# The first scan in whole steps of 1024 tokens, the second image's scores in one PSUM bank

**Trace summary.** The page is one execution under the profiler, slowest core; times in us unless marked ns, Lnnn a source line. Parts: engine busy times, 40 slices in busy tenths (PEclk is TensorE's granted clock), DMA queues, the critical chain, the costliest instruction groups (busy, mean ns, idle before and its releaser), DMA issues. The chain is left out here.

```text
span 1308.5 us, 11870 instructions; the slowest of 8 cores (1295.1 to 1308.5 us)
## 1 busy us (share of the span) xinstructions
PE 1068.4 (82%) x3731; PEld 347.6 (27%) x3731; DVE 1054.2 (81%) x1179; ACT 532.9 (41%) x761; POOL 765.6 (59%) x413
## 2 busy tenths in 40 slices
PE   5999999849999997697779999466657656869999
PEld 2332223312122221122224355011111101324454
DVE  1777673479899888899877886899999999577886
ACT  1245454346566554365501533333333333301532
POOL 1000000169999889897433760999999999003850
PEclk9999999959999999789999999678899999989999
DMA  6000000598897986565640000999899761000000
GB/s 177 1 1 13 13 10 17 142 261 244 197 209 171 223 195 153 148 173 136 185 137 1 1 1 19 207 234 230 195 250 231 176 171 30 1 0 1 1 1 25
DMA packets 46862, 149.80 MB, mean 114 GB/s; under 512 B 9232, under 2 KB 10000, under 8 KB 46672
## 3 DMA queue, kind: packets, MB, share of 16 engines
q1 hardware_dynamic: 41712, 146.03, 44.9%
q10 hardware_dynamic: 5088, 3.02, 1.0%
HBM read 129.00 MB, written 18.40 MB: 113 GB/s over the span
## 5 line engine op out<-in xcount | busy, mean ns | idle before, releaser
L1566 POOL TENSOR_TENSOR arena<-arena 128x1024 f32<-128x1024 f32 x192 | 447.6, 2361 | 51.7 <-POOLq L2334 33.6
L1266 PE MATMUL ps<-arena,later_pack 128*32 128x512 f32 x768 | 349.7, 661 | 133.6 <-POOL arena L1582 56.3
L1412 ACT ACTIVATE ps<-arena,later_pack 128x512 f32<-128x512 f32 (+1 forms) x288 | 234.1, 834 | 312.9 <-DVE arena L1496 253.4
L1482 DVE TENSOR_TENSOR_SCAN ps<-ps,arena 128x512 f32<-128x512 f32 (+1 forms) x185 | 300.5, 1637 | 10.6 <-ACT ps L1412 4.7
L1266 PEld LDWEIGHTS ps<-arena,later_pack 128*32 128x32 f32 x768 | 71.3, 118 | 404.7 <-issue 319.4
L1482 DVE TENSOR_TENSOR_SCAN arena<-ps,arena 128x512 f32<-128x512 f32 (+1 forms) x103 | 156.0, 1515 | 22.7 <-ACT ps L1412 10.9
L1068 DVE TENSOR_REDUCE arena<-ps 128x1 bf16<-128x512 f32 x192 | 124.4, 687 | 48.1 <-PE ps L768 47.3
L1582 POOL TENSOR_TENSOR arena<-arena 128x1024 f32<-128x1024 f32 x65 | 153.3, 2359 | 15.4 <-DVE arena L1482 15.4
L1496 DVE TENSOR_TENSOR arena<-ps,arena 128x512 f32<-128x512 f32 (+1 forms) x185 | 156.2, 871 | 0.0
L1005 ACT ACTIVATE arena<-ps 128x512 f32<-128x512 f32 x192 | 103.9, 593 | 90.1 <-PE ps L808 89.7
L808 PE MATMUL ps<-arena 64*128 64x512 f32 x384 | 112.4, 630 | 24.4 <-ACT arena L1005 17.1
(11 more groups left out here) (197 smaller groups left out, 1255.3 us busy)
## 6 DMA issues: line engine op xcount, KB each, us to landing
arena<-scan_dt SPq DMA_DIRECT2D x96, 512.0 KB, 5.9
arena<-scan_dtu SPq DMA_DIRECT2D x96, 512.0 KB, 7.9
arena<-scan_bc SPq DMA_DIRECT2D x32, 512.0 KB, 10.8
scan_dt<-arena SPq DMA_DIRECT2D x8, 512.0 KB, 10.1
scan_dtu<-arena SPq DMA_DIRECT2D x8, 512.0 KB, 7.5
scan_dt<-arena SPq DMA_DIRECT2D x8, 256.0 KB, 9.8
scan_dtu<-arena SPq DMA_DIRECT2D x8, 256.0 KB, 5.1
XN<-arena SPq DMA_DIRECT2D x24, 64.0 KB, 2.2
```

Source lines behind the costliest of these rows:

```text
L1266: mm = nc.tensor.matmul(ps[3][32 * q:32 * q + 32, HALF * h:HALF * h + HALF], sel_y[:, r, :], step[:, i % NBUF, HALF * h:HALF * h + HALF], ...
L1412: nc.scalar.activation(decay_place(i, p, last), dt_slots[i // 2 % dt_ring][:, cols], ACT.Exp, scale=v_na[:, at:at + 1]).then_inc(m_da, 1)
L1482: nc.vector.tensor_tensor_scan(h, rate[:, way], h_in[:, o], first if p else 0.0, ALU.mult, ALU.add).then_inc(m_h, 1)
L1566: pool.tensor_tensor(step[:, i % NBUF, :], du_slots[i // 2 % du_ring], Bb[2 * (k // 2) + f], ALU.mult).then_inc(m_bu, 1)
```

**Starting point.**

- time, median of 3: 1312.35 us (1311.14 to 1312.68)
- profiled execution's own time: 1310.33 us
- its span, slowest core: 1308.5 us
- busy over the span: PE 1068.4, DVE 1054.2, ACT 532.9, POOL 765.6 us
- first scan, with image 1's attention: about 270 to 640 us of the span
- image 0's attention and set-up: before it

**Task.**

```python
# block 1: attention
qkv = einsum('bnc,oc->bno', xt, qkv_w)            # 6 heads, d = 32, n = 1024
attn = softmax(einsum('bhnd,bhmd->bhnm', q, k) * SCALE)
out = einsum('bhnm,bhmd->bhnd', attn, v)          # then the projection, + bias
x = x + out
# block 2: selective scan, 4 directions, 192 channels, 16 states, 1024 tokens
def step(h, inp):
    dtt, ut, bt, ct = inp
    dA = exp(dtt[..., None] * A)                  # the decay
    h = h * dA + (dtt * ut)[..., None] * bt[:, :, None, :]
    y = einsum('bkdn,bkn->bkd', h, ct)
    return (h, y)
# then a layer norm over channels, GELU, x = x + y
# block 3: depthwise conv, top-k mask;  block 4: chunked scan (not touched)
```

**Patch.** In the first scan `cuts` becomes 1: decay, scan and product take 1024 tokens each, and there are two decay places of 1024 tokens (ps[2] and ps[1]) in place of three of 512. That leaves banks 0 and 1 for image 1's attention, so all its scores go through bank 0 and its sums through bank 1. A plan's tables now go by head: head e of a unit has a slot of its own, spaced by 5/4 of a slot, where a pair had 5/2. A score matmul waits until the exp of the head before has read bank 0; between the two heads' scores stands the sum of the head before. For image 0's attention (`p.whole`) both heads keep one slot.

```diff
--- before.py
+++ after.py
@@ -461,8 +461,9 @@
                         i += 1
                 assert i == 2 * PAIRS * 32
                 p.max_rows = {24: 0, 38: 1, 48: 2, 60: 3, 66: 4, 81: 5}
-                p.unit = [28 + u for u in range(16 * PAIRS)]
+                p.unit = [28 + i // 2 for i in range(32 * PAIRS)]
                 p.exp_lag = 0
+                p.sums_bank = 2
                 p.dt_apart, p.dt_clamp, p.dt_exp, p.dt_banks = 2, 1, 2, (0, 2, 1)
                 p.dt_max = 4
                 p.stored, p.spread, p.scaled = 2, 3, 5
@@ -477,8 +478,9 @@
                 p.source_norm = 2
             else:
                 p.norm, p.project, p.values, p.rough, p.max_rows = {}, {}, {}, {}, {}
-                p.unit = [3 + 5 * u // 2 for u in range(16 * PAIRS)]
+                p.unit = [3 + 5 * i // 4 for i in range(32 * PAIRS)]
                 p.exp_lag = 1
+                p.sums_bank = 1
                 p.dt_apart, p.dt_clamp, p.dt_exp, p.dt_banks = 4, 4, 5, (0,)
                 p.stored, p.spread, p.scaled = 6, 9, 12
                 p.sums_at, p.square_at, p.mean_at, p.var_at, p.rstd_at, p.normed_at = 6, 8, 9, 11, 12, 14
@@ -486,15 +488,20 @@
                 p.first_dt = 24
 
                 p.copied = 2
-                p.out_banks, p.low_banks = (0, 1, 2, 0), (0, 1, 2, 0)
+                p.out_banks, p.low_banks = (0, 1, 0, 1), (0, 1, 0, 1)
                 p.first_half = [132, 133]
                 p.out = 138
                 p.source_norm = 0
-            p.units = {hs: (u // 16, u % 16) for u, hs in enumerate(p.unit)}
-            p.exps = {hs + p.exp_lag: unit for hs, unit in p.units.items()}
-
-            p.summed = {hs: (u // 16, u % 16) for u, hs in enumerate(p.unit[1:] + [p.unit[-1] + 2])}
-            p.sums = {hs + 1: (t, k // 8) for hs, (t, k) in p.summed.items() if k % 8 == 7}
+            p.units, p.exps, p.summed, p.sums = {}, {}, {}, {}
+            both = 2 if p.whole else 1
+            for i, hs in enumerate(p.unit):
+                unit = (i // 32, i // 2 % 16, i % 2)
+                after = p.unit[i + both] if i + both < len(p.unit) else p.unit[-1] + 2
+                p.units.setdefault(hs, []).append(unit)
+                p.exps.setdefault(hs + p.exp_lag, []).append(unit)
+                p.summed.setdefault(after, []).append(unit)
+                if i % 16 == 15:
+                    p.sums[after + 1] = (i // 32, i // 16 % 2)
             p.out_at = p.first_half + [p.out, p.out + 1]
             p.lowered = [p.out + i for i in p.lowered_at]
             p.dt_at = [p.out + p.first_dt + p.dt_apart * u for u in range(6)]
@@ -540,7 +547,7 @@
 
 
         def score_bank(p, u, e):
-            return bank((4 if p.whole and u % 2 else 0) + e)
+            return bank((4 if u % 2 else 0) + e if p.whole else 0)
 
 
         def begun(of, hs):
@@ -792,36 +799,37 @@
 
 
 
-            def scores(t, k):
+            def scores(t, k, e):
                 m, j = k // 8, k % 8
                 u = 16 * t + k
-                if k == 0 and p.whole:
+                if k + e == 0 and p.whole:
                     pe.wait_ge(a_rc, 4 * (t + 1))
                     pe.wait_ge(a_vc, 4)
-                if u == 1 and p.whole:
+                if u == 1 and e == 0 and p.whole:
                     pe.wait_ge(a_qkc, copies_of(15))
-                free = u - 1 if p.whole else u
-                if free > 0:
-                    pe.wait_ge(a_e, 2 * free)
-                for e in range(2):
-                    own = rows_of_pair(e)
-                    nc.tensor.matmul(score_bank(p, u, e), KK[own, t, Q * j:Q * j + Q], QQ[own, t, HALF * m:HALF * m + HALF],
-                                     start=True, stop=True).then_inc(a_st, 1)
-
-
-
-            def head_sums(t, k):
+                free = 2 * (u - 1) if p.whole else 2 * u + e
+                if free > 0 and not (p.whole and e):
+                    pe.wait_ge(a_e, free)
+                own = rows_of_pair(e)
+                nc.tensor.matmul(score_bank(p, u, e), KK[own, t, Q * j:Q * j + Q], QQ[own, t, HALF * m:HALF * m + HALF],
+                                 start=True, stop=True).then_inc(a_st, 1)
+
+
+
+            def head_sums(t, k, e):
                 j, u = k % 8, 16 * t + k
-                pe.wait_ge(a_e, 2 * u + 2)
-                if u == 0:
-                    if p.whole:
-                        pe.wait_ge(a_one, 2)
-                elif j == 0:
-                    pe.wait_ge(a_oc, u // 8)
-                for e in range(2):
-                    mm = nc.tensor.matmul(bank(2)[64 * e:64 * e + 64, :], V[:, j, 2 * t + e, :],
-                                          PT[:, 2 * (u % 2) + e, :], start=(j == 0), stop=(j == 7))
-                mm.then_inc(a_pv, 1)
+                if not (p.whole and e):
+                    pe.wait_ge(a_e, 2 * u + (2 if p.whole else e + 1))
+                if e == 0:
+                    if u == 0:
+                        if p.whole:
+                            pe.wait_ge(a_one, 2)
+                    elif j == 0:
+                        pe.wait_ge(a_oc, u // 8)
+                mm = nc.tensor.matmul(bank(p.sums_bank)[64 * e:64 * e + 64, :], V[:, j, 2 * t + e, :],
+                                      PT[:, 2 * (u % 2) + e, :], start=(j == 0), stop=(j == 7))
+                if e:
+                    mm.then_inc(a_pv, 1)
 
 
             def project_out(m, o):
@@ -830,7 +838,7 @@
                 if p.whole:
                     pe.wait_ge(*((a_rc, 20), (a_x, 1), (a_e, 96), (a_e, 96))[2 * m + o])
                 else:
-                    pe.wait_ge(*((a_e, 96), (a_e, 96), (a_oc, 6), (a_x, 1))[2 * m + o])
+                    pe.wait_ge(*((a_e, 96), (a_oc, 6), (a_x, 1), (a_x, 2))[2 * m + o])
                 for c, kk in enumerate(CT):
 
                     mm = nc.tensor.matmul(bank(p.out_banks[2 * m + o]), w_p[0:kk, c, 128 * o:128 * o + 128],
@@ -896,11 +904,11 @@
                     del to_come[:1]
                 if hs in p.max_rows:
                     max_rows(p.max_rows[hs])
-                if hs in p.units:
-                    scores(*p.units[hs])
+                for unit in p.units.get(hs, ()):
+                    scores(*unit)
                 roughs(to_come[:1])
-                if hs in p.summed:
-                    head_sums(*p.summed[hs])
+                for unit in p.summed.get(hs, ()):
+                    head_sums(*unit)
                 roughs(to_come[1:])
                 if p.whole and hs == p.out:
                     keep_clock(6, bank(7))
@@ -973,7 +981,7 @@
                     if w > 0:
                         act.wait_ge(a_u, 32 * w)
                         act.wait_ge(a_dl, 32 * w)
-                    nc.scalar.activation(OC[:, :], bank(2), ACT.Copy).then_inc(a_oc, 1)
+                    nc.scalar.activation(OC[:, :], bank(p.sums_bank), ACT.Copy).then_inc(a_oc, 1)
 
 
                 if hs - 1 in p.sums:
@@ -995,15 +1003,13 @@
                         rows, c = rows_of_head(2 * t + e)
                         act.dma_start(RDB[rows, c, HALF * m:HALF * m + HALF],
                                       den_d[2 * t + m, e:e + 1, :].to_broadcast([DH, HALF])).then_inc(a_rl, 16)
-                if hs in p.exps:
-                    t, k = p.exps[hs]
+                for t, k, e in p.exps.get(hs, ()):
                     u = 16 * t + k
-                    if u >= 2:
+                    if u >= 2 and e == 0:
                         act.wait_ge(a_pv, u - 1)
-                    for e in range(2):
-                        act.wait_ge(a_st, 2 * u + e + 1)
-                        nc.scalar.activation(PT[:, 2 * (u % 2) + e, :], score_bank(p, u, e), ACT.Exp,
-                                             scale=DH ** -0.5).then_inc(a_e, 1)
+                    act.wait_ge(a_st, 2 * u + e + 1)
+                    nc.scalar.activation(PT[:, 2 * (u % 2) + e, :], score_bank(p, u, e), ACT.Exp,
+                                         scale=DH ** -0.5).then_inc(a_e, 1)
                 for e in range(2):
                     if hs - 1 - e in p.max_rows:
                         pair = p.max_rows[hs - 1 - e]
@@ -1204,7 +1210,7 @@
 
 
         def cuts(last):
-            return 1 if last else 2
+            return 1
 
 
         def pieces(k, last):
@@ -1232,12 +1238,13 @@
 
 
 
-        PLACES = 3
+        def places(last):
+            return 3 if last else 2
 
 
         def decay_place(i, p, last):
-            d = cuts(last) * i + p
-            return (ps[2], ps[1], ps[0])[d % PLACES][:, :] if last else bank((4, 5, 3)[d % PLACES])
+            return (ps[2], ps[1], ps[0])[i % places(last)][:, :]
+
 
         def local(k, last):
 
@@ -1401,8 +1408,8 @@
                     act.wait_ge(p_dt, 32 * b + 32)
                 if i // 2 >= 2 and p == 0:
                     act.wait_ge(m_dtl[i // 2 % dt_ring], 16 * block_loads(i // 2, dt_ring))
-                if d >= PLACES:
```

(13 more changed lines are left out.)

**Predicted.** TensorE was taken as the limit while image 1's attention runs inside the first scan. The sum was 1312 + 77 (pairs) - 20 (overlap) + 3 (waits) - 10 (last third), about 1362 us, range 1335 to 1392.

**Effect.** The kernel now needs 7.3% more time.

| | before | after |
|---|---|---|
| time, median | 1312.51 us | 1406.33 us |
| range of the runs | 1311.14 to 1315.79 | 1405.65 to 1407.96 |
| span of the profiled execution, slowest core | 1308.5 us | 1404.6 us |
| DVE busy over the span | 1054.2 us | 1038.7 us |
| PE busy over the span | 1068.4 us | 1166.3 us |

The ratio after to before is 1.0732, 95% interval 1.0704 to 1.0760: 94 us slower. Forecast was 1362 us with a range of 1335 to 1392. The direction was right, the size was too small by 44 us.

What follows compares the result with a forecast made beforehand.

Steps and rivals of the forecast that it cites:

- The main cause: Image 1's attention, first scan: a head sum between a pair's two scores ends their running side by side, adding 77 us.
- TensorE is the limit in that stretch: First scan with image 1's attention: TensorE bounds the time, busy 50.00 of 50 us from 350 to 400 us.
- A pair goes from 2.07 to 3.68 us: Image 1's scores and head sums: four records in turn take 1.84 us; 1.61 us more for each of 48 pairs.
- 20 us back by overlap of head sums and selection sums: TensorE, image 1's attention: some head sums beside selection sums in other columns may overlap them, 20 us allowed back.
- The selection sums themselves: TensorE, first scan: a step's four records run one behind the other, 0.46 us each, 1.84 us a step.
- A few us of waits: Image 1's scores: each score's wait for the exp before it may add a few us, 3 in the sum.
- 10 us gained in the last third of the scan: First scan, last third, TensorE busy 42.99 of 50 us: some 35 steps gain about 0.3 us each, 10 us.
- Whole steps in the stretch with the attention: VectorE's scan of 1024 saves 0.23 us a step, but this buys nothing while TensorE limits.
- The other way that I named: First scan: heads still run side by side, 96 steps gain 0.3 us each, ending near 1285 us; chance of faster 0.06.

**Why the prediction missed the size.**

Two stretches of the first scan are meant below. The stretch with the attention runs from VectorE's first scan to image 1's last exp, the last stretch from there to the last product with C.

**The main cause, and it was forecast.** The change puts another matmul between the two heads' scores, and between their sums. Before, the two scores of a pair used 64 rows of the array each and ran side by side, and the two sums used 64 columns each and did the same. With only the order changed in the kernel before (heads in turn, two score banks, scan in halves) the stretch with image 1's attention went from 216.1 to 314.2 us and the kernel to 1408.19 us. The changed kernel took 1406.33. With the work of a pair put back to 2.11 us in the changed kernel, by leaving half of the score and sum matmuls out, it took 1307.26 us, with every other slot and wait, the whole steps and the one score bank as in the changed kernel. The order on TensorE is therefore the cause of the 94 us.

**TensorE is the limit in that stretch: right.** It was busy 200.5 of 216.1 us before and 309.1 of 323.9 us after. Its idle time didn't grow.

**A pair goes from 2.07 to 3.68 us: the step that failed.** I priced two matmuls in turn at 1.84 us, the time of the two selection sums of a step. These two have the same shape and follow each other directly. A head's score and a head's sum now stand alone between matmuls of other shapes, and take 1.06 and 1.00 us each: 4.11 us a pair. The rows of before pointed there: the trace shows eight records of selection sums that write the same columns from start to start in 3.55 us where four, with another shape behind them, take 1.84. The second pair of matmuls thus adds 1.71, or 0.855 us for one matmul. A single one between other shapes costs 0.15 to 0.20 us more than that. Over 48 pairs the growth is 2.04 x 48 = 98 us and not 77. The Trainium skill, "TensorEngine Tiling (Array Packing)", Tiling Modes, Key Properties, says that changing the tiling mode, unlike changing the tile, drains the engine. The trace agrees that such a change costs time: 1.06 us for a lone score against 0.855 for one more selection sum behind another. What the 0.15 to 0.20 us are made of no run parted. They are close to one weight load of the shape (189 ns for a score, 135 for a head sum in the page of after), which is as good a candidate.

**20 us back by overlap of head sums and selection sums: wrong.** In the changed kernel's trace a selection sum follows a head sum in 57 places at full clock, and each took 1.00 to 1.01 us from start to start, as ahead of another score. By the program about half of them write disjoint columns (26 of the 47 slots that hold both), and they didn't overlap either. A head sum is 128 rows by 64 columns and a selection sum 128 by 32. The same section of the Trainium skill lists these as two modes, and a change of mode drains; the 57 equal times agree. I allowed this gain from an analogy with a pair of equal tiles, with no row that showed it.

**The selection sums themselves: a term that the sum left out.** I took their four records a step as one behind the other throughout. Before, in four places of the stretch, two steps' sums for different columns stood together and ran side by side, eight records in 1.85 us, and in seven more two steps' sums followed each other one by one, 3.55 us (in one of them with a wait between, not counted). The heads' slots of the change stand between them everywhere. The 58 steps in the stretch thus go from 98.5 us (36 x 1.84, 7 x 3.55 and 4 x 1.85) to 106.7 (58 x 1.84): 8 us more, by the same mechanism as the pairs. This sum is an estimate from rows. No run put the selection sums back alone; with half of the score and sum matmuls left out they stood together again, so that run got these 8 us back too.

**A few us of waits: they didn't come.** Of the 107.8 us in the stretch 98 are the pairs and 8 the selection sums. TensorE's idle time fell by 0.8 us. Its clock gave about 1 us: at the start matmuls took double until 302.6 us in the trace after and until 293.4 before, 9.1 us more at half speed or 4.6 us lost, but before lost some 3 us later, with a granted clock of 0.96 from 340 to 380 us and from 420 to 460, where after had 1.00 from 302.6 us to the end of the stretch. About 1 us I have not placed.

**10 us gained in the last third of the scan: the time came, the reason only in part.** The last stretch went from 135.7 to 124.2 us. But with the attention's part of the change alone, and the scan still in halves, it took 124.9 to 132.1 us over the eight cores (median 126.9), against 129.7 to 135.7 before (median 132.5) and 123.4 to 125.6 with the whole change (median 124.6). So most of the drop needs no whole steps: in the longer stretch with the attention VectorE gets further ahead and has fewer steps left. At image 1's last exp it has done 61.5 steps before, 62.5 with the attention's part alone and 63 with the whole change, and a step of the last stretch takes an estimated 3.8 us before (132.5 for 34.5). What the whole steps give is 1412.11 against 1406.33 us for the kernel, 5.8 us, and 2.3 us by the medians of the last stretch: some 2 to 6 us and not 10. That the sum of the two came out near my 10 is luck.

**Whole steps in the stretch with the attention: no gain, as forecast.** With the attention's part of the change alone that stretch took 320.8 to 322.4 us over the eight cores, with the whole steps 321.8 to 323.9.

**The sum again, with the measured terms:** 1312 + 98 + 8 + 1 - 11 = 1408 us, against 1406.33 measured. The missing 44 us are the pair's price (21), the overlap (20) and the selection sums (8), less 2 for waits and clock (1 in place of 3), 1 in the last stretch and 2 that this sum is over.

The other way that I named, that the heads still run side by side and the kernel ends near 1285 us, is ruled out by the 4.11 us of a pair.

The reason that the change had to part the heads is the number of banks. Two whole decay places take four banks and the selection sums two, which leaves two, one of them for the head sums. Each head's scores of a unit, 512 columns, fill a bank as the program cuts it, so the one that is left can't hold both. That both heads' scores can't simply share one bank side by side, at half the width, is a rule of the same page of the Trainium skill (Restrictions and Gotchas, PSUM Pressure: row tiles that run at once must write to different banks). No run here tried it.

**What to carry to other kernels.**

Before you move a matmul between two others, see in the timeline whether the two run side by side: four records in the time of two. The partner is free, and the price of parting them is a whole matmul each time, to be set against what the freed bank buys (here 98 us against some 2 to 6). Look also at what else ran side by side only because it stood together: here the selection sums of two steps, 8 us. Price a lone matmul by a row of a lone matmul, and allow an overlap only where a row shows one for these very shapes. A gain on an engine that isn't the limit (VectorE's 0.22 us a step) counts only in the steps where it becomes the limit.

**What the runs showed of the hardware.**

The cost of standing alone was not expected: 0.855 us for one more 128x32 matmul behind one of the same shape and columns, 1.00 for a 128x64 one and 1.06 for a 64x128 one between other shapes, and 1.05 for a 128x128 one. The number of runs of equal shape in the stream is itself a cost, an estimated 0.13 to 0.20 us each from these rows (0.13 is 1.84 less two times 0.855).

Two steps' 128x32 matmuls on different columns run side by side when they stand together (eight records in 1.85 us); a 128x64 matmul and a 128x32 one on different columns don't (1.00 us and then the next).

TensorE's clock at the start of the scan is worth a look too. Both kernels begin the stretch with a granted clock of 0.50, the lower of the two levels (1.2 GHz), where a pair's two scores side by side (x4) take 2.0 us and a lone one (x2) as much. Before:

```profile
286.51 2.08 PE L808 MATMUL ps<-arena 64*128 64x512 f32 x4 [10.90 <-ACT arena L1005]
...
293.43 1.13 PE L808 MATMUL ps<-arena 64*128 64x512 f32 x4
```

After:

```profile
285.96 2.07 PE L814 MATMUL ps<-arena 64*128 64x512 f32 x2 [10.61 <-ACT arena L1011]
...
291.22 2.07 PE L814 MATMUL ps<-arena 64*128 64x512 f32 x2 [1.30 <-ACT arena L1011]
...
302.57 1.18 PE L814 MATMUL ps<-arena 64*128 64x512 f32 x2
```

Before, TensorE worked without a gap from 286.5 us and its matmuls had their full-speed lengths from 293.4 us on. After, a gap of 1.30 us stood ahead of 291.2, and the full speed came at 302.6 us. What decides when it rises was not tested.
